# Attention B, second token tile: scores of four heads in one block, two heads in each PSUM bank

### Which function is being tuned?

```python
scores = jnp.einsum('bhqd,bhkd->bhqk', q, k) / math.sqrt(HD)
causal = jnp.tril(jnp.ones((s, s), bool))
scores = jnp.where(causal[None, None], scores, jnp.finfo(jnp.float32).min)
probs = jax.nn.softmax(scores.astype(jnp.float32), axis=-1).astype(q.dtype)
out = jnp.einsum('bhqk,bhkd->bhqd', probs, v)
out = out.transpose(0, 2, 1, 3).reshape(b, s, H * HD)
return out @ wo + bo
```

### Which lines change?

The four heads of a block have their scores computed one pair right after the other; heads 0 and 2 go to the two halves of one bank, heads 1 and 3 to those of the other. The block waits until the four maxima of the block before it have been read, and each maximum waits until all four heads' scores are written. The exponentials of the third and fourth head of a block (but for the last block) move to the start of the next block's first step on ScalarE, and their reciprocals move with them. The first tile keeps its order.

```diff
--- before.py
+++ after.py
@@ -109,6 +109,8 @@
 ROPES = 8
 LEAD_QK, LEAD_ROPE, LEAD_ADD = 5, 4, 2
 LAG_NORM, LAG_T, LAG_PV, LAG_SPLIT, LAG_O = 1, 2, 3, 4, 5
+
+FOUR = 4
 NSTAGE = 8
 NOT = 3
 
@@ -269,6 +271,12 @@
         m_bank = [v_bank, qk_bank]
         xt_bank = [[t_bank, y_bank[1]], [t_bank, s_bank[0]]]
         h2t_bank = [[qk_bank, v_bank], [t_bank, v_bank]]
+
+        def scores_at(j):
+
+            tile = JOBS[j][0]
+            at = j % FOUR // 2 * T if tile else 0
+            return s_bank[j % 2][:, at:at + P * (tile + 1)]
 
         out_bank = [o_bank if j % 2 == 0 else qk_bank if j == H + 1 else y_bank[1 - JOBS[j][0]] for j in range(NJ)]
 
@@ -617,12 +625,14 @@
                 for s in range(V1_AT[0], NJ + LAG_SPLIT):
                     if 0 <= s - LAG_SPLIT < NJ:
                         split_ot_high(s - LAG_SPLIT)
+                    for j in exps_at(s)[0]:
+                        exp_job(j)
                     if 0 <= s - LAG_T < NJ:
                         copy_pt_job(s - LAG_T)
                     if 0 <= s - LAG_NORM < H:
                         normalise(s - LAG_NORM)
-                    if 0 <= s < NJ:
-                        exp_job(s)
+                    for j in exps_at(s)[1]:
+                        exp_job(j)
                     if 0 <= s - O_SPLIT_AT < H:
                         split_out_high(s - O_SPLIT_AT)
                     if s in V1_AT:
@@ -745,9 +755,9 @@
                     i, n = j % NPROBS_B, P * (tile + 1)
                     if j >= NPROBS_B:
                         dve.wait_ge(pt_psum_b, j - NPROBS_B + 1)
-                    dve.wait_ge(scores_b, j + 1)
+                    dve.wait_ge(scores_b, j - j % FOUR + FOUR if tile else j + 1)
                     dve.sem_inc(dve_passed, 1)
-                    dve.tensor_tensor_reduce(probs_b[:, i, 0:n], s_bank[j % 2][:, 0:n], mask_b[tile], -SCALE_B, -MASKED,
+                    dve.tensor_tensor_reduce(probs_b[:, i, 0:n], scores_at(j), mask_b[tile], -SCALE_B, -MASKED,
                                              ALU.add, ALU.min, neg_max_b[:, i:i + 1]).then_inc(masked_b, 1)
 
                 def row_inverse(j):
@@ -948,13 +958,15 @@
                             route_step(0, N_ROUTE - 1)
 
                     tail(0)
-                    if 0 <= s - LAG_NORM < NJ:
-                        row_inverse(s - LAG_NORM)
+                    for j in inverses_at(s)[0]:
+                        row_inverse(j)
                     tail(1)
                     if s == 0:
                         rope(LEAD_ROPE)
                     if 0 <= s < NJ:
                         max_job(s)
+                    for j in inverses_at(s)[1]:
+                        row_inverse(j)
                     tail(2)
                     if 0 <= s - LAG_SPLIT < NJ:
                         split_ot_low(s - LAG_SPLIT)
@@ -1154,12 +1166,13 @@
                     tile, p = JOBS[j][0], JOBS[j][1] // 2
                     pe.wait_ge(rot_done, p + 1)
 
-                    pe.wait_ge(*((masked_b, j) if j >= 2 else (v_done, VBLOCKS)))
+                    first = j - j % FOUR if tile else j
+                    pe.wait_ge(*((masked_b, first) if j >= 2 else (v_done, VBLOCKS)))
                     n = P * (tile + 1)
                     for x in range(2):
                         for i in range(2):
                             r = slice(i * HALF, (i + 1) * HALF)
-                            ins = pe.matmul(s_bank[(j + i) % 2][:, 0:n],
+                            ins = pe.matmul(scores_at(j + i),
                                             rot[r, p, x, 0:P] if tile else q0_rot[p % NROT][r, x, :], rot[r, p, x, P:P + n],
                                             start=(x == 0), stop=(x == 1), skip_group_check=True)
                             if x == 1:
@@ -1349,8 +1362,11 @@
 
 
                 for s in range(-LEAD_QK, NJ + LAG_O):
-                    if 0 <= s < NJ and s % 2 == 0:
+                    if 0 <= s < H and s % 2 == 0:
                         score_pair(s)
+                    if H <= s < NJ and s % FOUR == 0:
+                        score_pair(s)
+                        score_pair(s + 2)
                     if s in V1_AT:
                         project_v(1, V1_AT.index(s))
                     if 0 <= s - LAG_T < NJ:
@@ -1406,6 +1422,34 @@
 EXP_AT, TILT_AT = ROUTE_AT, ROUTE_AT + (R_GAP + ROUTE_OFFSET) // STAGES_PER_STEP
 
 
+def exps_at(s):
+
+
+
+    if not 0 <= s < NJ:
+        return [], []
+    if s < H:
+        return [], [s]
+    late = [s - 2, s - 1] if s % FOUR == 0 and s >= H + FOUR else []
+    return late, [s] if s % FOUR < 2 or s >= NJ - FOUR else []
+
+
+def inverses_at(s):
+
+
+    if not LAG_NORM <= s < NJ + LAG_NORM:
+        return [], []
+    if s <= H or s == NJ:
+        return [s - 1], []
+    if s % FOUR == 0:
+        return [s - 2, s - 1], []
+    if s % FOUR == 1:
+        return [], [s - 1]
+    if s % FOUR == 2:
+        return [s - 1], []
+    return [], [s - 1] if s >= NJ - FOUR else []
+
+
 def make_consts():
 
     f32 = np.float32
```

### Where does the old version spend its time?

How to read it: one execution, slowest core, us unless ns; L and a number is a source line. 1 busy time by engine, 2 the same in 40 slices (tenths; PEclk the granted TensorE clock), 3 DMA queues, 4 the chain that set the end, 5 groups by cost and what they waited for, 6 DMA issues and landing times.

```text
span 137.6 us, 2979 instructions; the slowest of 8 cores (136.5 to 137.6 us)
## 1 busy us (share of the span) xinstructions
PE 128.5 (93%) x939; PEld 103.7 (75%) x939; DVE 91.5 (67%) x347; ACT 85.6 (62%) x255; POOL 79.4 (58%) x104
## 2 busy tenths in 40 slices
PE   5999999997999999999999998999999999999950
PEld 2589654433879989898999886678889888979840
DVE  1066692149665778987977944788974377687783
ACT  4165808888786215665845769767774478886820
POOL 4029993139999997999797794233543134010250
PEclk9999999999999999999999999999999999999999
DMA  3999989823777730000000003993000000000011
GB/s 79 221 264 310 229 232 284 275 79 77 198 198 206 217 104 5 0 0 2 0 5 0 2 0 98 252 341 155 0 5 0 2 0 5 2 0 0 0 42 39
DMA packets 6911, 13.51 MB, mean 98 GB/s; under 512 B 880, under 2 KB 2032, under 8 KB 6640
## 3 DMA queue, kind: packets, MB, share of 16 engines
q1 hardware_dynamic: 6608, 13.06, 33.8%
q10 hardware_dynamic: 288, 0.26, 0.8%
HBM read 13.05 MB, written 0.26 MB: 97 GB/s over the span
## 4 chain that ended last, share of the span: by engine, by line
PE 80%; DVE 9%; issue 4%; ACT 3%; POOL 2%; DVEq 0%; ACTq 0%; POOLq 0%
PE s_bank L1162 9%; PE t_bank L1173 5%; PE qk_bank L125 3%; PE y_bank L126 3%; PE y_bank L125 3%; PE y_bank L127 3%; PE o_bank L1192 3%; PE v_bank L125 3%; PE y_bank L1192 3%; PE s_bank L1286 3%; PE v_bank L1237 3%; PE v_bank L126 3%; PE v_bank L127 3%; PE qk_bank L126 3%; PE qk_bank L127 3%
## 5 line engine op out<-in xcount | busy, mean ns | idle before, releaser
L414 POOL TENSOR_TENSOR w_lo<-stage,w_hi 128x512 fp32r<-128x512 f32 x24 | 30.0, 1284 | 15.1 <-ACT w_hi L473 15.1
L544 ACT ACTIVATE pt_b<-t_bank 128x128 f32<-128x128 f32 (+1 forms) x32 | 10.6, 330 | 19.3 <-PE t_bank L1173 19.2
L428 POOL TENSOR_TENSOR arena<-arena,rows_b 128x256 f32<-128x256 f32 x16 | 10.0, 623 | 18.9 <-DVE rows_b L756 18.9
L521 ACT ACTIVATE arena<-arena,rows_b 128x128 f32<-128x128 f32 (+1 forms) x32 | 14.4, 449 | 4.0 <-DVE rows_b L750 3.9
L750 DVE CUSTOM_DVE_ANT_0 arena<-s_bank,consts 128x128 f32<-128x128 f32 (+1 forms) x32 | 11.3, 353 | 7.7 <-issue 4.6
L439 POOL TENSOR_TENSOR rot<-qk_ring 128x384 f32<-128x384 f32 x16 | 16.2, 1011 | 0.0
L739 DVE SCALAR_TENSOR_TENSOR qk_ring<-qk_bank,cols,consts 128x256 f32<-128x256 f32 x32 | 13.2, 476 | 3.5 <-PE qk_bank L127 3.5
L421 POOL TENSOR_TENSOR w_lo<-stage,w_hi 128x256 fp32r<-128x256 f32 x16 | 11.7, 735 | 5.4 <-ACT w_hi L480 5.3
L473 ACT ACTIVATE w_hi<-stage 128x512 fp32r<-128x512 f32 x24 | 14.0, 632 | 0.5 <-DMA stage<-w_b_dram 0.4
L739 DVE SCALAR_TENSOR_TENSOR qk_ring<-v_bank,cols,consts 128x256 f32<-128x256 f32 x32 | 13.2, 475 | 0.0
L1173 PE MATMUL t_bank<-consts,arena 128*128 128x128 f32 x48 | 11.5, 294 | 0.6 <-ACT arena L528 0.5
(11 more groups left out here) (298 smaller groups left out, 385.1 us busy)
## 6 DMA issues: line engine op xcount, KB each, us to landing
stage<-w_b_dram SPq DMA_DIRECT2D x32, 256.0 KB, 4.1
arena<-w_moe_dram SPq DMA_DIRECT2D x2, 1024.0 KB, 10.7
qk_ring<-rows_dram SPq DMA_DIRECT2D x1, 640.0 KB, 6.0
consts<-consts_dram SPq DMA_DIRECT2D x1, 392.0 KB, 7.2
arena<-w_a_dram SPq DMA_DIRECT2D x2, 144.0 KB, 4.8
arena<-xt_dram SPq DMA_DIRECT2D x1, 256.0 KB, 4.3
xs<-x_dram SPq DMA_DIRECT2D x1, 256.0 KB, 6.7
arena<-w_out_a_dram SPq DMA_DIRECT2D x1, 256.0 KB, 6.9
```

Of the source, the lines that this page charges most:

```text
L414: pool.tensor_tensor(w_lo[:, region(c)], stage[c % NSTAGE][:, :], w_hi[:, region(c)].bitcast(F32), ALU.subtract).then_inc(w_lo_done, 1)
L521: act.activation(probs_b[:, i, 0:n], probs_b[:, i, 0:n], ACT.Exp, bias=neg_max_b[:, i:i + 1], scale=-1.0, accum_out=row_sum_b[:, i:i + 1]) ...
```

### How fast was the old version?

| what | value |
|---|---|
| time, median of 3 runs | 141.16 us (140.22 to 150.13) |
| the profiled execution's own time | 139.38 us |
| its span on the slowest core | 137.6 us (cores 136.5 to 137.6) |
| TensorE matmul (PE) busy | 128.5 us, 93% |
| VectorE (DVE) busy | 91.5 us, 67% |
| ScalarE (ACT) busy | 85.6 us, 62% |
| GpSimd (POOL) busy | 79.4 us, 58% |
| PE, DVE, ACT, POOL busy in 86 to 114 us | 27.70, 19.55, 18.48, 9.79 of 28 us |
| granted TensorE clock there | 1.00 |

### Did it help?

The edit cost 0.92% of the run time.

The changed kernel takes 141.69 us (median of 13 runs, 141.37 to 142.25), the kernel before 140.86 us in the same series. The ratio is 1.0092, with a 95% interval of 1.0072 to 1.0113: slower by about 1.3 us, which is within 2%. The ratio compares only executions in which neither die ran behind the other at a lower clock; the two medians themselves differ by 0.83 us.

The account below looks back on a forecast made before the run. TensorE was taken to bound the kernel around the change. The block terms, 0.6 + 0.9 - 0.3, summed to +1.2 us, taken as +0.7, giving 141.8 us, range 140.2 to 143.2.

Parts of the forecast that it names:

- First and second block: In tile 1's first two blocks, the next scores wait for VectorE's maxima: 0.6 us, then 0.9 us lost.
- Third block: Tile 1's third block, with 2.3 us of gate and expert matmuls, waits for nothing and gives 0.3 us back.
- Fourth block: Tile 1's last block ends on maximum, exponential, inverse and normalisation as before: no change.
- The seams: On TensorE, two of four switches between 64-row and 128-row matmuls vanish: 0.29 us per pair, at most 1.2 us.
- The last step: The summed loss of +1.2 us is taken as +0.7, since VectorE can use the score block for leftovers.

### Why was the prediction right, and where a step of it was off?

**The main cause.** With two heads in each PSUM bank, the kernel makes VectorE wait with the first head's scores until TensorE has written all four, so the first maximum of a block starts 2.2 us after the block's first matmul where it started 1.3 us after it. VectorE's string of four maxima, with reciprocals and layernorm stages between, then ends too late for TensorE, which has only 4.4 us of other work before the next block: the next scores start 0.57 us after the fourth maximum does. The first four heads take 7.33 us in place of 6.66: the start is 0.91 later, the string from the first to the fourth maximum 4.58 us in place of 4.81. This is shown twice. Without 16 of those layernorm stages the first stretch of four heads (from one block's first scores to the next block's) takes 6.44 us in the changed kernel and 6.50 in the kernel before, while with them it takes 7.33 and 6.66: the whole loss of that stretch is gone. And with four banks for the first block, so that each maximum waits for its own pair alone, that stretch took 7.25 us where the changed kernel took 7.84 on a core at the same granted clock (0.81), the untouched next stretch 7.74 in both, and cores at full clock (mean 0.989 or more) had spans of 137.8 us instead of 138.4, against 137.3 in the kernel before. The Trainium skill, "PSUM — Partial Sum Buffer", section "PSUM bank collisions raise a hardware error", says why the four-head wait can't simply be dropped: two engines may not touch one bank in the same 32 partitions at once, even at different addresses. No run here shows such a collision, as all kernels wait.

**First and second block: the mechanism was right.** The forecast had the next block of scores wait for the fourth maximum, which costs 0.6 us in the first block and 0.9 in the second. They measured +0.67 and +0.71; in the second, the string to the end of the fourth maximum was put at 5.1 us and took 4.9. The way the time is lost was told only in part: the forecast had all of it at the start of the next scores. In the first block 0.89 us of it is a wait of the transpose of head 0, whose reciprocal stands on VectorE behind the second maximum; the next scores wait 0.3 more (transpose to scores 1.42 us where 1.11 is usual). In the second block it is 0.55 (transpose to transpose 1.64 where 1.09 is usual) and 0.4. It is one late string, felt at several places, and the fourth maximum is what ends the block: the distance from its start to the next scores is 0.57 to 0.58 us in both blocks, with the exponentials moved and with them at their old place.

**Third block: right.** With 2.3 us of gate and expert matmuls more in it, it was forecast to wait for nothing and to give back 0.3 us; it gave 0.32.

**Fourth block: mis-sized.** No change was forecast, since it ends on the same chain of maximum, exponential, reciprocal and normalisation. It cost 0.25 us. The fourth maximum starts 5.78 us after the block's first scores in place of 5.89, but from there to the last transpose it takes 2.38 us in place of 2.02: the third and the fourth maximum are only 0.74 us apart in place of 1.33, and the last exponential starts on ScalarE, which is still busy, 0.85 us after the start of its maximum in place of 0.47.

**The seams: right in kind.** A seam is the gap where TensorE goes from 128-row to 64-row matmuls or back; the forecast let each merge of two pairs of scores save 0.29 us, if nothing else waits. Two merged pairs of scores take 1.93 us up to the next transpose where two single ones took 2.12. The 0.29 us also counts the gap in front of the scores; the third block, the one without a wait, shows that much (0.32). In the first two blocks the wait for VectorE sets the end, so the seams give nothing of their own there. The Trainium skill, "TensorEngine Tiling (Array Packing)", section "Key Properties", says that a change of the tiling mode drains TensorE; the trace agrees, with 0.1 us ahead of the 64-row matmuls and 0.19 behind them.

**The last step was wrong: taking +0.7 where the sum said +1.2.** The forecast took 0.5 us off its sum on the view that VectorE would catch up during the score blocks. The measured loss is 1.1 us on cores at full clock (138.4 against 137.3) and 1.31 us in the four stretches of one core, so nothing of the 0.5 came: the string of maxima is 0.23 and 0.18 us shorter in the first two blocks, which the sum held already, against a start that is 0.91 later. That 141.8 us came out so close to 141.69 is in part luck. The forecast's base, 141.16 us, was high by 0.3 against the median of the longer series (140.86) and by 0.8 against what the ratio of 1.0092 gives (141.69 / 1.0092 = 140.4), and this made up for a step that was too small.

**What did not cause it.** The profiled run of the changed kernel had a mean granted clock of about 0.82 from 48 to 64 us on four cores, ahead of tile 1; the first scores of tile 1 were 1.56 us late on one of these and 0.44 on a core where the dip was short. But when the kernel ran again, cores at full clock throughout were still 1.1 us behind. The moved exponentials were not the main part either: with all of them at their old place the four stretches take 31.15 us, against 31.36 with the move and 30.05 in the kernel before. That they would save time was my view ahead of that run, and it was wrong: with the move the string of the first four maxima is 0.21 us longer (4.58 against 4.37). Of that 0.15 is one 128x256 layernorm instruction that took 0.55 us beside GpSimd's normalisation and 0.40 where GpSimd was idle, and the rest fits one reciprocal more between the second and the third maximum.

**What stays open.** No run moved the reciprocals and the exponentials apart from each other, and the 0.4 us between the two orders by spans comes from two chips. The kernel with four banks has no trace at full clock. In the longer series every execution of the changed kernel had cores with a mean clock of 0.98 or less, while the clocks of the kernel before are on record for its profiled execution alone (0.990 to 0.999); so how much of the ratio of 1.0092 is the clock, and whether the change has a part in the dip, is not shown.

### What carries over to other kernels?

Before two tiles are put into one PSUM bank to save switches on TensorE, count what their reader loses: it can start only when the last writer of the bank is done. The gain here was 0.3 us per merge, the price a reader that starts 0.9 us later in a period in which it was already busy 82 to 87% of the time (5.74 of 7 us and 6.10 of 7 in the kernel before, from 86 to 100 us). Read a neighbouring engine's load in the stretch and not over the span (VectorE's 67% hid this). And look for the instruction of that engine's string that releases the bottleneck, here the fourth maximum: with one reciprocal of 0.16 us back ahead of the second maximum a wait of TensorE fell from 0.89 to 0.26 us, and the block still ended only 0.2 us earlier.

### What did the runs show of the hardware that I had not expected?

The granted TensorE clock can fall ahead of the region under study, in a stretch whose code the change leaves alone. Windows of the changed kernel, core 0 (window, its length, busy us and instruction counts of PE, PEld, DVE, ACT and POOL, then clock, DMA share, GB/s):

```profile
40.00:48.00 8.00, 8.00 (x59) 7.31 (x58) 5.31 (x16) 3.72 (x9) 8.00 (x9) 1.00 0.87 208
48.00:64.00 16.00, 16.00 (x119) 14.76 (x118) 12.73 (x46) 7.89 (x31) 13.72 (x20) 0.82 0.07 20
```

TensorE was busy without a pause before the fall and after it, and the level is neither 1.2 nor 2.4 GHz. In the later runs most cores stayed at 0.81 from about 40 us on, through tile 1, and a core's whole span went from about 138 to about 149 us. The Trainium skill, "TensorE: Matmul & The Clock Gate", Part 1, names a peak-current limit that takes a whole die to 13/16 of the clock (0.8125) when its cores run dense matmuls together, and holds it while the load lasts. The level of 0.81 agrees with that; the rest differs here. In one execution of the changed kernel cores 4 and 5 had a mean clock of 0.994 and 0.995 while cores 6 and 7 of the same die had 0.860 and 0.859, and in every execution on record cores 0 and 1, 2 and 3, 4 and 5, 6 and 7 were above or below a mean of 0.9 together. And above the clock was back at 1.00 from 64 to 68 us with TensorE busy for all of these 4 us. A median of one series is therefore no measure of a 1% change on 8 cores: pairs of runs on one chip, and spans of cores at equal clock, were.
